# Selecting each expert's first 64 tokens in eight rounds of eight instead of nine, on other steps of the query stage

## The edit

The rounds go from nine to eight, and the sixteen operations that are left come on another list of query steps. KM has 8 * ROUNDS + 64 columns, so it becomes 128 wide instead of 136. Eight rounds of eight yield the first 64 tokens of each half, as many as an expert takes.

```diff
-ROUNDS = 9
+ROUNDS = 8
...
-TOP_STEPS = [9, 11, 13, 14, 16, 17, 23, 25, 26, 28, 29, 31, 33, 36, 39, 41, 44, 47]
+TOP_STEPS = [9, 11, 13, 16, 17, 23, 25, 28, 30, 32, 34, 36, 38, 41, 44, 47]
```

## The computation

```python
B, S, H = (2, 128, 256)          # the kernel's input has 4 x 512 tokens
E, K, F = (64, 8, 96)
CAP = 64
...
topk_w, topk_idx = jax.lax.top_k(scores, K)
...
slot_expert = topk_idx.reshape(-1)
slot_token = jnp.repeat(jnp.arange(T), K)
onehot = jax.nn.one_hot(slot_expert, E, dtype=jnp.int32)
pos = (jnp.cumsum(onehot, axis=0) * onehot).sum(-1) - 1
valid = pos < CAP
dest = jnp.where(valid, slot_expert * CAP + pos, E * CAP)
buf = jnp.zeros((E * CAP + 1, h), xf.dtype).at[dest].set(xf[slot_token])
xb = buf[:E * CAP].reshape(E, CAP, h)
gate = jnp.einsum('ech,ehf->ecf', xb, w_gate)
up = jnp.einsum('ech,ehf->ecf', xb, w_up)
hmid = jax.nn.silu(gate) * up
yb = jnp.einsum('ecf,efh->ech', hmid, w_down).reshape(E * CAP, h)
```

## Where the time went without the edit

| | before |
|---|---|
| median of the runs | 561.19 us |
| profiled execution, its own time | 558.72 us |
| its span in the trace | 556.9 us |
| TensorE (PE) busy in the span | 512.9 us, 92% |
| VectorE (DVE) busy | 417.5 us, 75% |
| ScalarE (ACT) busy | 359.1 us, 64% |
| GpSimd (POOL) busy | 332.4 us, 60% |

### Its profile

How to read it: one execution, slowest core, us unless ns; L and a number is a source line. 1 busy time by engine, 2 the same in 40 slices (tenths; PEclk the granted TensorE clock), 3 DMA queues, 4 the chain that set the end, 5 groups by cost and what they waited for, 6 DMA issues and landing times.

```text
span 556.9 us, 12283 instructions
## 1 busy us (share of the span) xinstructions
PE 512.9 (92%) x4010; PEld 350.3 (63%) x4010; DVE 417.5 (75%) x1141; ACT 359.1 (64%) x1120; POOL 332.4 (60%) x480
## 2 busy tenths in 40 slices
PE   2999889988999799999999999999999999999895
PEld 1555445544566466677666776666776666777784
DVE  5488788999997877877888787788787778873111
ACT  2578678787676666776677776776777667772000
POOL 0112268988999436766555775555766557662663
PEclk9999999999999999999999999999999999999999
DMA  8997230023101303444343434334444334312874
GB/s 240 263 363 240 44 76 11 2 42 93 54 2 4 109 14 75 119 88 106 79 103 77 100 95 91 91 77 79 104 88 106 79 70 110 78 32 31 241 222 133
DMA packets 76540, 56.11 MB, mean 101 GB/s; under 512 B 28864, under 2 KB 74816, under 8 KB 76352
## 3 DMA queue, kind: packets, MB, share of 16 engines
q1 hardware_dynamic: 69328, 45.51, 29.8%
q0 software_dynamic: 6144, 9.44, 10.0%
q10 hardware_dynamic: 1008, 0.39, 0.3%
HBM read 38.82 MB, written 13.34 MB: 94 GB/s over the span
## 4 chain that ended last, share of the span: by engine, by line
PE 54%; DVE 19%; POOL 11%; issue 8%; ACT 4%; DMA 3%; SPq 0%; POOLq 0%; DVEq 0%; ACTq 0%
PE psum L1348 14%; PE psum L1359 10%; PE psum L1327 5%; PE psum L1329 5%; PE psum L1328 5%; PE psum L1379 4%; DVE small L1095 3%; DVE queries L1012 3%; POOL work L516 3%; PE psum L1218 2%; POOL work L572 2%; POOL work L535 2%; DVE work L1004 2%; POOL work L533 2%; POOL work L574 2%
## 5 line engine op out<-in xcount | busy, mean ns | idle before, releaser
L516 POOL TENSOR_SCALAR work<-work,small 128x32 f32<-128x32 f32 (+15 forms) x224 | 111.4, 506 | 113.0 <-DVE small L1101 112.7
L768 ACT ACTIVATE work<-psum,small 128x512 f32<-128x512 f32 (+3 forms) x256 | 132.1, 526 | 12.6 <-DVE small L1095 11.5
L1095 DVE TENSOR_REDUCE small<-psum 128x2 f32<-128x832 f32 (+15 forms) x128 | 92.4, 722 | 36.0 <-PE psum L1331 33.7
L1348 PE MATMUL psum<-constants,work 128*128 128x128 f32 x640 | 96.3, 280 | 5.0 <-POOL work L516 3.7
L1348 PEld LDWEIGHTS psum<-constants,work 128*128 128x128 f32 x640 | 69.3, 141 | 33.3 <-issue 16.4
L1359 PE MATMUL psum<-work,values 128*64 128x256 f32 x640 | 80.8, 381 | 2.5 <-DVE work L1112 1.6
L1287 PE MATMUL psum<-work 128*128 128x512 f16 x320 | 79.0, 379 | 1.2 <-ACT queries L614 1.2
L776 ACT ACTIVATE work<-psum 128x512 f32<-128x512 f32 (+3 forms) x128 | 56.1, 438 | 35.2 <-PE psum L1348 34.9
L1112 DVE COPY work<-psum 128x512 f32<-128x512 f32 (+3 forms) x128 | 62.0, 484 | 17.3 <-PE psum L1348 15.1
L1327 PE MATMUL psum<-keys_t,queries 128*128 128x448 f16 (+15 forms) x256 | 69.9, 279 | 2.4 <-DVE queries L1012 1.4
L1329 PE MATMUL psum<-keys_t,queries 128*128 128x448 f16 (+15 forms) x256 | 69.9, 279 | 0.0
(11 more groups left out here) (141 smaller groups left out, 948.3 us busy)
## 6 DMA issues: line engine op xcount, KB each, us to landing
work<-in_L_ffn_w_gate_dram SPq DMA_DIRECT2D x32, 192.0 KB, 3.1
work<-in_L_ffn_w_up_dram SPq DMA_DIRECT2D x32, 192.0 KB, 3.7
work<-in_L_ffn_w_down_dram SPq DMA_DIRECT2D x32, 192.0 KB, 3.9
moe_sums<-queries SPq DMA_DIRECT2D x1, 4224.0 KB, 19.7
work<-moe_sums SPq DMA_DIRECT2D x32, 128.0 KB, 2.4
queries<-in_L_attn_h_dram SPq DMA_DIRECT2D x4, 512.0 KB, 11.7
queries<-in_L_attn_w_o_dram SPq DMA_DIRECT2D x2, 1024.0 KB, 16.8
token_rows<-work SPq DMA_DIRECT2D x1, 2048.0 KB, 8.0
```

What stands on the lines that cost most here:

```text
L516: pool.tensor_scalar(x, x, rinv[:, g % 4, s:s + 1], 1.0, ALU.mult, ALU.mult).then_inc(s_nrm[s], 1)
L768: ins = act.activation(PR[g % 4][:, s, 0:n], bank[:, 2 * (g % 2) + s, 0:n], ACT.Exp, bias=nmax[:, g % 4, s:s + 1], accum_out=sums[:, g % 4 ...
L1095: dve.tensor_reduce(nmax[:, g % 4, :], bank[:, x:x + 2, 0:keys(t)], AX.X, ALU.max, negate=True)\
L1348: ins = pe.transpose(bank[:, 4 + s, k * P:(k + 1) * P], PR[g % 4][:, s, k * P:(k + 1) * P], ident)
```

## Expected

The prediction took VectorE to bound the query stage, with GpSimd next: 2.9 us for the round plus about 0.1 for the merge, less a few tenths for waits, about 2.7 us less, gave 558.5 us, range 556.8 to 560.6.

## Timing with the edit

Run time stayed within half a per cent, down by 0.41%.

The changed kernel takes 559.27 us (median of 22 runs, 556.36 to 561.81) against 561.51 us before (22 runs beside them), a ratio of 0.9959 with a 95% interval of 0.9941 to 0.9977: 2.3 us less (1.3 to 3.3). The profiled execution took 557.88 us, its span is 556.0 us.

What follows compares the result with a forecast made beforehand.

Steps and rivals of the forecast that it cites:

- the rival that the prediction feared: Query stage just ahead of the merge: denser steps 34 to 47 make VectorE late, attention's rhythm worsens, 562.5 us; no separate chance.
- VectorE sets the pace from 93 to 162 us: Query stage: VectorE, busy 68.67 of 69.00 us, is the limit, so work removed from it is on the path.
- 2.9 us for the round: Query stage: VectorE time of the removed maximum, replacement, copy and two tiny copies, less overlap at their edges.
- 0.1 for the narrower merge: Merge after the rounds: working over 128 columns instead of 136 saves about 0.1 us more.
- a few tenths for steps where VectorE would wait: Query stage: a few tenths of the 2.9 us expected to be lost to steps where VectorE now waits.
- nothing is added: Whole change: it adds no work; the other steps of the list only shift operations.
- The bound by the next engine: Query stage: GpSimd waited only 3.5 us for what VectorE released, so the stage shortens by little more than that.
- The gain reaches the end: Last merge, DRAM trip and attention behind it: the rest of the saving reaches the kernel's end, about 2.7 us.

## Looking back

### Why the prediction was nearly right

**The main cause** is the VectorE work of the removed round. With eight rounds, the stretch of the rounds, from the first maximum to the 64x64 copy that opens the merge, takes 65.79 us instead of 68.38, the whole selection until the keys by slot are back from DRAM 84.70 us instead of 86.97, and the kernel 0.9959 of its time (559.27 us against 561.51). This holds whichever steps the operations stand on: eight rounds on the old steps, without 14 and 26, took 65.81 us for the rounds, 84.45 us for the selection and 0.9968 of the time; nine rounds on the new steps took 68.30 us, 87.28 us and 1.0002. The new step list is worth nothing that these runs can tell from zero. So the rival that the prediction feared, denser steps 34 to 47 that make VectorE late ahead of the merge (562.5 us, a price that no row gave), did not come.

**VectorE sets the pace from 93 to 162 us: right.** It was busy 68.67 of 69 us before and 68.34 after, so what is taken from its work shortens the stage as long as nothing else comes in the way. Part of that busy time is itself waiting, though: the eight small copies took 3.5 us in the changed kernel and 1.1 us when they were done as reductions (below).

**The size, 2.9 us for the round and 0.1 for the narrower merge, less a few tenths for steps where VectorE would wait, 2.7 in all: 0.4 us too much, since the 64x64 copy stood in no term of the sum.** In the two traces the stretch of the rounds went from 68.38 to 65.79 us, 2.59 us less, which is what a round less a few tenths should give. VectorE's busy time in it fell by 2.73 us (68.12 to 65.39) and its idle time rose by 0.14 us (0.26 to 0.40), so the waits forecast are there, but account for less than half of the tenths lost. The merge itself, from the end of the 64x64 copy to the end of its last maximum, saved 0.13 us (11.01 to 10.88). But the copy between them took 0.19 us before and 0.77 after, a loss of 0.58 us, where the prediction had said that nothing is added. The trip through DRAM and the wait for it were 0.13 us shorter (7.39 to 7.26). 2.59 + 0.13 - 0.58 + 0.13 = 2.27 us, the shift seen. The time forecast, 558.5 us, was 0.8 us too low; 0.3 us of that is its starting point, 561.19 us over three runs where 22 runs gave 561.51.

**What holds the copy is GpSimd.** Three of the copies in the changed kernel (start, duration):

```profile
141.54 0.16 DVE L1025 COPY first_of_halves<-eight_keys 128x8 f32<-128x8 f32 x1
148.70 0.72 DVE L1025 COPY first_of_halves<-eight_keys 128x8 f32<-128x8 f32 x1
...
159.35 0.77 DVE L1030 COPY first_of_halves<-first_of_halves 64x64 f32<-64x64 f32 x1
```

and of GpSimd's operations beside them:

```profile
148.67 0.73 POOL L535 TENSOR_TENSOR work<-work 128x256 f32<-128x256 f32 x1
...
159.34 0.72 POOL L535 TENSOR_TENSOR work<-work 128x256 f32<-128x256 f32 x1
```

GpSimd's operation from 148.67 ends at 149.40 and the copy beside it at 149.42; the one from 159.34 ends at 160.06 and the 64x64 copy at 160.12. Each of the seventeen copies of 128x8 in the two traces ended 0.02 to 0.04 us behind an operation of GpSimd. In the trace before, the 64x64 copy and GpSimd's operation began together:

```profile
161.84 0.19 DVE L1030 COPY first_of_halves<-first_of_halves 64x64 f32<-64x64 f32 x1
161.84 0.78 POOL L535 TENSOR_TENSOR work<-work 128x256 f32<-128x256 f32 x1
```

Here the copy took only its 0.19 us, and it was GpSimd's operation that took longer, 0.78 us instead of 0.73. So a copy of 8 numbers for each partition costs 0.15 to 0.72 us by the moment at which it comes. With the copies done as reductions over an axis of one, the eight took 0.14 us each beside the same operations of GpSimd, the 64x64 one 0.21 us, and the stage became shorter again, 84.70 to 83.64 us. The kernel's time went the same way (0.9934 of before, with an interval of 0.9909 to 0.9959, which overlaps that of the changed kernel). The Trainium skill, page "SBUF — State Buffer", section "Who interferes with whom", states that VectorE and GpSimd share a pair of ports that one of them holds for a whole instruction, that a copy can need this pair and a reduction on trn2 never does; the trace agrees, with 0.16 to 0.72 us for the eight copies and 0.137 to 0.139 us for the eight reductions.

**The bound by the next engine, about GpSimd's 3.5 us of waits: right, but its row was read too short.** The prediction took them for waits on what VectorE had released. The row names ScalarE's copy of the queries (L700) as the releaser; ScalarE in turn waited for VectorE's product with the sine, from 93 to 172 us of the trace before:

```profile
ACT work L700 <- DVE work L1004: 16.4, 24, 1.7
```

So VectorE held GpSimd by way of ScalarE, as at 111.12 us, where ScalarE began after 1.72 us of waiting for VectorE, and GpSimd at 111.80 us after 0.85 us of waiting for ScalarE. GpSimd's waits fell to 0.8 us with the change. Taking another 8.5 us from VectorE (maxima and replacements on 512 of 1024 keys, which leaves out the later tokens of each half) brought only 0.90 us more in the rounds (65.79 to 64.89 us), with no wait of GpSimd left and 7.5 us of waits of VectorE for TensorE, whose weight loads waited 10.4 us for GpSimd. From before that is 68.38 - 64.89 = 3.49 us, the bound of 3.5: GpSimd's busy time in the rounds stayed the same (61.72 us and 61.75), and its idle time fell by 3.52 us (6.66 to 3.14). To the end of the wait for the keys it was 1.67 us more, 3.9 us from before, since the 64x64 copy there took 0.19 us again and the trip through DRAM was 0.21 us shorter.

**The gain reaches the end: right.** The last addition of expert rows to the sums in DRAM, at the end of attention, began 2.26 us earlier, and the median fell by 2.24 us. That the two agree so closely is partly luck, as the interval of the runs is 1.3 to 3.3 us.

### What to carry to other kernels

Where one engine is full and the next one waits only a few us in the whole stage, those waits bound what any cut on the first can bring: here GpSimd's waits of 3.5 us did, and when 0.8 us of them was left, 8.5 us less work on VectorE brought 0.90 us in its stretch. Before crediting a reordered list of steps, run the removed work and the new order apart; here the order was worth nothing that could be told from zero. And a small VectorE copy beside a busy GpSimd costs by its phase: leave its spread (0.15 to 0.77 us) in the range, or use a form that doesn't wait for GpSimd.

### What the runs showed of the hardware beside this

Where a stage lies in the span can't be compared between executions, only its length: the first maximum began between 93.46 and 97.16 us in six kernels whose work before it is the same. The granted TensorE clock goes with it: in the order of the first maximum (93.46, 93.56, 94.54, 94.70, 95.92 and 97.16 us) its mean from 42 to 50 us was 1.00, 1.00, 1.00, 0.83, 0.57 and 0.50, and in the third it was 0.95 from 60 to 93 us, where the others had 1.00. The windows from 38 to 50 us of the trace before (stretch, length, busy time of PE, PEld, DVE, ACT and POOL, granted clock, DMA):

```profile
38.00:42.00 4.00, 2.83 (x16) 1.46 (x15) 3.96 (x19) 2.96 (x10) 2.64 (x4) 1.00 1.08 381
42.00:50.00 8.00, 7.52 (x40) 4.55 (x39) 7.29 (x32) 6.62 (x19) 1.30 (x2) 1.00 0.78 267
```

and of the changed kernel with the copies as reductions:

```profile
38.00:42.00 4.00, 2.81 (x13) 1.42 (x12) 3.96 (x18) 2.84 (x10) 2.65 (x4) 0.77 1.08 382
42.00:50.00 8.00, 8.00 (x19) 3.77 (x19) 4.35 (x18) 2.69 (x10) 0.00 (x0) 0.50 0.88 301
```

TensorE was busy for 2.8 of the first 4 us in both, behind a stretch in which it was full (8.00 of 8 us from 30 to 38 us, at 1.00); in one execution the clock stayed at 2.4 GHz, in the other it fell within these 4 us (0.77 in the mean) and was 1.2 GHz (0.50) for the next 8 us, and the stage behind began 3.7 us later. The same happened in some executions where attention begins, behind the wait for the slot keys: from 187 to 190 us the granted clock was 0.50 in the kernel with reductions and 1.00 in the changed one. This goes with the spread of the runs: of the runs of the kernel before that were taken beside the experiments, those with a mean granted clock of 0.998 or 0.999 took 557.8 to 559.0 us, those with 0.991 to 0.993 took 560.4 to 562.6 us. So an effect of 2 us is told better by the length of its stage in the traces than by a few runs.
